# Gathering the column-tiled matmuls of a cross-attention kernel into two runs per head pair

### Which function is being tuned?

```python
hn = layernorm(x)                                  # (2, 256, 256)
q_hk = (hn @ Wq.T).reshape(b, s, H, K)             # H = 16, K = 128
q_big = einsum('bshk,hkq->bshq', q_hk, w_kc_q)     # q = 192
kv_rope = kv_c * cos + rotate_half(kv_c) * sin     # (2, 512, 64)
q_r = einsum('bshq,hqr->bhsr', q_big, W_qr)        # r = 64
k_r = einsum('bld,hdr->bhlr', kv_rope, W_kr)
attn = softmax(einsum('bhsr,bhlr->bhsl', q_r, k_r))
ctx_c = einsum('bhsl,bld->bhsd', attn, kv_rope)    # 64 numbers per head and token
ctx_lat = einsum('bhsd,hkd->bshk', ctx_c, w_kc_kv)
x = x + tanh(g_xattn) * (ctx_lat.reshape(b, s, H * K) @ Wo.T)
x = x + tanh(g_ffn) * moe(layernorm(x))
```

### What was edited?

The context products of a batch (`attend`), which stood in two slots each (3 and 4; 6 and 7), are now made in one slot each: those of the previous pair's second batch in slot 2, behind `fold_r` and `fold_b`, those of the first batch in slot 7. `fold_r` moves from slot 0 to slot 2, `fold_b` from 1 to 2, `fold_f` from 1 to 3, `fold_a` from 2 to 4, the queries from 5 to 6. `fold_f` is one 128-row product with an operand that holds the two heads' blocks on its diagonal and zeros elsewhere (64 more columns in the load of `raw_a`), instead of two products of 64 rows each. In slot 2 the attend stands before the transposes; the order within the other slots is unchanged. ScalarE and VectorE take their copies and splits of these products in other slots to match.

```diff
--- before.py
+++ after.py
@@ -30,7 +30,7 @@
 EP = E // 2
 NP = EP + 1
 W1COLS = 2 * 2 * (R + HK)
-W2COLS = DC + 2 * DIM
+W2COLS = 2 * DC + 2 * DIM
 W3COLS = 2 * (DC + DIM)
 GU = NC * 2 * P
 FW = GU + DIM
@@ -80,7 +80,7 @@
         raw_a = sb("raw_a", [P, W2COLS])
         raw_b = sb("raw_b", [P, W3COLS])
         rT = sb("rT", [P, HK])
-        foldF = sb("foldF", [P, 2, DC])
+        foldF = sb("foldF", [P, 2 * DC])
         A_hi = sb("A_hi", [P, NC, P], F32R)
         A_lo = sb("A_lo", [P, NC, P], F32R)
         Bout_hi = sb("Bout_hi", [P, HP, DIM], F32R)
@@ -360,9 +360,9 @@
                         act.wait_ge(s["small_loaded"], 48)
                         copy(gate_hl[:, :, 0, :], gate_raw[:, :, :], "gate_hi")
                         nc.scalar.activation(gain[:, :], gain_raw[:, :], ACT.Tanh).then_inc(s["gain_done"], 1)
-                    if not first and i in (1, 5):
+                    if not first and i in (0, 4):
                         copy_ctx(t - 1, i // 4)
-                    if i == 6 and not last:
+                    if i == 7 and not last:
                         q_hi(t + 1, 0)
                     exponentials(t, i)
                     if i >= 2:
@@ -374,9 +374,9 @@
                     if last and i in (3, 5):
                         make_pick(i // 2, i // 2)
                     if not last:
-                        if i == 2:
+                        if i == 3:
                             copy_B(t + 1)
-                        if i == 3:
+                        if i == 4:
                             fold_hi(t + 1)
 
             pair(0, True, False)
@@ -479,8 +479,7 @@
 
             def copy_F(t):
                 hold("F_made", t + 1)
-                v.tensor_copy(foldF[:, 0, :], bank[6][:, 0:DC]).then_inc(s["F_copied"], 1)
-                v.tensor_copy(foldF[:, 1, :], bank[7][:, 0:DC]).then_inc(s["F_copied"], 1)
+                v.tensor_copy(foldF[:, :], bank[6][:, 0:2 * DC]).then_inc(s["F_copied"], 1)
 
             def B_split_lo(t):
                 hold("B_hi", t + 1)
@@ -578,18 +577,18 @@
                         q_lo(t, 1)
                     if first and i == 1:
                         K_split_lo(1)
-                    if not first and i in (2, 5):
+                    if not first and i in (1, 4):
                         ctx_split_lo(t - 1, i // 4)
                     if not last:
-                        if i == 0:
+                        if i == 2:
                             copy_rT(t + 1)
-                        if i == 1:
+                        if i == 3:
                             copy_F(t + 1)
-                        if i == 3:
+                        if i == 4:
                             B_split_lo(t + 1)
-                        if i == 4:
+                        if i == 5:
                             fold_lo(t + 1)
-                        if i == 6:
+                        if i == 7:
                             q_lo(t + 1, 0)
                     invert(t, i)
 
@@ -757,19 +756,16 @@
 
                 hold("rT_copied", t + 1)
                 hold("raw_a_loaded", t * 16 + 16)
-                for h in range(2):
-                    last = mm(bank[6 + h][:, 0:DC], rT[R * h:R * h + R, :], raw_a[R * h:R * h + R, 0:DC],
-                              start=True, stop=True)
-                last.then_inc(s["F_made"], 1)
+                mm(bank[6][:, 0:2 * DC], rT[:, :], raw_a[:, 0:2 * DC], start=True, stop=True).then_inc(s["F_made"], 1)
 
             def fold_a(t):
 
-                hold("F_copied", 2 * t + 2)
+                hold("F_copied", t + 1)
                 for h in range(2):
                     for c in range(NC):
-                        at = DC + h * DIM + c * P
+                        at = 2 * DC + h * DIM + c * P
                         last = mm(bank[6][:, c * P + h * DC:c * P + (h + 1) * DC], raw_a[:, at:at + P],
-                                  foldF[:, h, :], start=True, stop=True)
+                                  foldF[:, h * DC:(h + 1) * DC], start=True, stop=True)
                 last.then_inc(s["A_made"], 1)
 
             def fold_b(t, last_copied=True):
@@ -878,30 +874,31 @@
                     if not first or i >= 2:
                         hold("exp_made", t * TILES + i - 1)
                     scores(t, i, first)
-                    if not last and i == 0:
-                        fold_r(t + 1)
+                    if i == 2:
+                        if not last:
+                            fold_r(t + 1)
+                            fold_b(t + 1)
+                        if not first:
+                            attend(t - 1, 1, range(NL))
                     if i >= 2:
                         transposes(t, i - 2, free=not first or i >= 4)
                     elif not first:
                         transposes(t - 1, TILES + i - 2)
                     if not last:
-                        if i == 1:
-                            fold_b(t + 1)
+                        if i == 3:
                             fold_f(t + 1)
-                        if i == 2:
+                        if i == 4:
                             fold_a(t + 1)
-                        if i == 5:
+                        if i == 6:
                             queries(t + 1)
-                    if not first and i in (3, 4):
-                        attend(t - 1, 1, (first_half, second_half)[i - 3])
                     if last and i == 1:
                         project(1, (0, 1, 2))
                     if last and i == 2:
                         project(0, (0, 1, 2))
                     if last and i == 5:
                         project(0, (3, 4, 5, 6))
-                    if i >= 6:
-                        attend(t, 0, (first_half, second_half)[i - 6], free=not first)
+                    if i == 7:
+                        attend(t, 0, range(NL), free=not first)
 
             pair(0, True, False)
             with pe.Fori(1, HP - 1) as t:
@@ -1109,7 +1106,10 @@
     fq = fq.reshape(HP, 2, 2, QH, R + HK).transpose(0, 3, 1, 2, 4).reshape(HP, QH, W1COLS)
 
     by_pair = lambda a: a.reshape(HP, 2, HK, -1).transpose(0, 2, 1, 3).reshape(HP, HK, -1)
-    fa = np.concatenate([Wkr.transpose(0, 2, 1).reshape(HP, P, DC), by_pair(Wq.reshape(H, HK, DIM))], axis=2)
+    kr = np.zeros((HP, 2, R, 2, DC), f32)
+    for h in range(2):
+        kr[:, h, :, h, :] = Wkr.transpose(0, 2, 1).reshape(HP, 2, R, DC)[:, h]
+    fa = np.concatenate([kr.reshape(HP, P, 2 * DC), by_pair(Wq.reshape(H, HK, DIM))], axis=2)
     fb = by_pair(np.concatenate([kckv, Wo.T.reshape(H, HK, DIM)], axis=2))
     by_chunk = lambda a: a.T.reshape(NC, P, -1).transpose(1, 0, 2)
     gate_in = by_chunk(gate)
```

### What did one profiled run look like?

One profiled execution on the slowest core, in us unless ns is written; L12 is line 12 of the kernel. 1 busy time (PEld: TensorE's weight loads), 2 busy tenths in 40 slices (PEclk: granted clock), 3 DMA queues, 4 the chain that ended last, 5 costly groups with the idle time before them and its releaser, 6 DMA issues.

```text
span 306.8 us, 5386 instructions
## 1 busy us (share of the span) xinstructions
PE 293.5 (96%) x1674; PEld 223.6 (73%) x1674; DVE 235.7 (77%) x485; ACT 158.9 (52%) x341; POOL 68.4 (22%) x48
## 2 busy tenths in 40 slices
PE   2898999999999999999999999999999999999994
PEld 2756766667676666677899678888888888888883
DVE  2678878788787878776667987778878788878783
ACT  2458777777777868788537323333223333223311
POOL 0800000000000000024120244434444433444400
PEclk9999999999999999999999999999999999999999
DMA  7932121212120300003110454444554544553101
GB/s 238 329 91 83 41 83 38 81 38 81 37 83 9 110 0 0 0 0 105 51 53 1 116 175 150 152 153 154 163 165 140 161 158 151 166 171 120 37 0 68
DMA packets 14427, 30.33 MB, mean 99 GB/s; under 512 B 2192, under 2 KB 2960, under 8 KB 14416
## 3 DMA queue, kind: packets, MB, share of 16 engines
q1 hardware_dynamic: 14416, 30.19, 32.0%
HBM read 29.52 MB, written 0.66 MB: 98 GB/s over the span
## 4 chain that ended last, share of the span: by engine, by line
PE 88%; DVE 5%; DMA 2%; ACT 2%; POOL 1%; issue 1%; SPq 1%; DVEq 0%; ACTq 0%; POOLq 0%
PE bank L934 29%; PE bank L985 14%; PE bank L852 10%; PE bank L840 9%; PE bank L832 7%; PE bank L833 4%; PE bank L794 4%; PE bank L870 3%; DMA ctx_sb<-in_ctx 2%; PE bank L771 2%; DVE nmax L553 1%; PE bank L752 1%; PE bank L782 1%; ACT prob L329 1%; DVE in_hi L694 1%
## 5 line engine op out<-in xcount | busy, mean ns | idle before, releaser
L252 POOL TENSOR_TENSOR ffn_lo<-ffn_raw,ffn_hi 128x768 fp32r<-128x768 f32 x33 | 61.5, 1863 | 205.9 <-ACT ffn_hi L287 205.9
L424 ACT ACTIVATE probT<-bank 128x512 f32<-128x512 f32 x32 | 19.1, 598 | 80.3 <-PE bank L934 80.3
L329 ACT ACTIVATE prob<-bank,nmax 128x512 f32<-128x512 f32 x64 | 44.1, 689 | 30.3 <-DVE nmax L553 30.1
L934 PE MATMUL bank<-nT_hi,ffn_hi 128*128 128x512 f32 (+1 forms) x144 | 54.5, 378 | 0.0
L934 PE MATMUL bank<-nT_lo,ffn_hi 128*128 128x512 f32 (+1 forms) x144 | 54.2, 376 | 0.0
L934 PE MATMUL bank<-nT_hi,ffn_lo 128*128 128x512 f32 (+1 forms) x144 | 54.2, 376 | 0.0
L553 DVE TENSOR_REDUCE nmax<-bank 128x1 f32<-128x512 f32 x64 | 44.0, 688 | 12.9 <-PE bank L833 11.1
L689 DVE TENSOR_TENSOR prob<-probT 128x512 f32<-128x512 f32 x29 | 45.4, 1566 | 2.1
L840 PE MATMUL bank<-con,prob 128*128 128x128 f32 x256 | 38.8, 274 | 1.0 <-DVE prob L562 1.0
L840 PEld LDWEIGHTS bank<-con,prob 128*128 128x128 f32 x256 | 31.0, 140 | 10.5 <-issue 1.5
L287 ACT ACTIVATE probT<-bank 128x512 f32<-128x512 f32 x64 | 37.8, 590 | 1.1 <-PE bank L840 1.1
(11 more groups left out here) (119 smaller groups left out, 402.5 us busy)
## 6 DMA issues: line engine op xcount, KB each, us to landing
ffn_raw<-in_w_experts SPq DMA_DIRECT2D x33, 384.0 KB, 3.5
probT<-routed SPq DMA_DIRECT2D x60, 128.0 KB, 2.9
raw_b<-in_w_fold_b SPq DMA_DIRECT2D x8, 320.0 KB, 3.1
raw_r<-in_w_fold_r SPq DMA_DIRECT2D x8, 288.0 KB, 2.9
raw_a<-in_w_fold_a SPq DMA_DIRECT2D x8, 288.0 KB, 2.9
x_sb<-in_x SPq DMA_DIRECT2D x2, 256.0 KB, 4.6
result<-fin SPq DMA_DIRECT2D x4, 128.0 KB, 1.8
con<-in_consts SPq DMA_DIRECT2D x1, 352.0 KB, 5.4
```

Of the source, the lines that this page charges most:

```text
L252: nc.gpsimd.tensor_tensor(ffn_lo[slot][:, :], ffn_raw[slot][:, :], ffn_hi[slot][:, :].bitcast(F32), ALU.subtract).then_inc(s["w_lo"], 1)
L329: nc.scalar.activation(prob[i % 4][:, :], bank[i % 2][:, :], ACT.Exp, bias=nmax[:, i:i + 1], accum_out=rsum[:, i:i + 1]).then_inc(s["exp_m ...
L934: last = mm(dst[:, cols], w, y[:, c, cols], start=(n == 0), stop=(n == 3 * NC - 1))
```

### What were the times without the change?

| what | value |
| --- | --- |
| measured time, median of 3 (lowest to highest) | 309.24 us (307.91 to 309.27) |
| span of the profiled execution | 306.8 us |
| PE, PEld busy | 293.5 us (96%), 223.6 us (73%) |
| VectorE, ScalarE, GpSimd busy | 235.7 us (77%), 158.9 us (52%), 68.4 us (22%) |
| granted TensorE clock, all 40 slices of the span | 9 tenths or more (2.4 GHz) |
| chain that ended last, by engine | PE 88%, DVE 5%, the others 2% or less |
| one pair in the attention, row maximum of tile 7 to that of the next pair | from 79.39 us to 95.62 us |
| TensorE from the first instruction of a group to the next group's start | fold_r 97.63 to 98.22, fold_b 99.70 to 100.28, fold_f 100.28 to 100.65, fold_a 101.65 to 102.46, queries 91.37 to 92.85 |
| VectorE in 79.60 to 97.00 us | 13.91 us busy of 17.40 |

### What was predicted before the run?

TensorE was taken to bound the attention, VectorE and ScalarE's chain just behind. Waits of 2.0 us less about 1.0 us saved, written as +0.9 us a pair, gave about +6 us over seven pairs; forecast 314 us, range 305 to 319.

### What happened to the run time?

The kernel now needs 2.2% more time.

The changed kernel took 315.94 us (median of 4 runs, 315.92 to 316.11), the kernel before 309.25 us beside it: a ratio of 1.0218, 95% interval 1.0197 to 1.0239. It is slower by 6.7 us, or 2.2%. The profiled execution has a span of 314.1 us against 306.8 us, at the same granted clock of 9 tenths or more in every slice. TensorE's busy time fell and its share of the chain did too.

What follows compares the result with a forecast made beforehand.

Steps and rivals of the forecast that it cites:

- Saved work: TensorE in the attention: six visits to column tiling a pair become two, plus the one-product F fold, about 1.0 us a pair.
- the visit to column tiling: TensorE's entry into column tiling, with some loss on leaving: estimated to cost 0.15 to 0.25 us for each visit.
- The F fold as one product: F fold on TensorE: one product was to save some 0.2 us a pair.
- Waits: TensorE in slots shorter than the tile chain, with two score banks between: waits of some 2.0 us a pair.
- ahead of the context run in slot 2: Slot 0 to the transposes' copy the context run needs: chain takes about 4.5 us, TensorE has work for 3.7 us.
- normalised probabilities behind row maxima that run late: Slot 3 to the normalisation that slot 6's transposes need: chain takes 5.7 us, TensorE has 4.5 us of work.
- The sum over the kernel: Whole kernel: net +0.9 us a pair, about +6 us over seven pairs; 314 us, as waits partly absorb one another.
- The strongest way to a faster kernel: Attention: a visit costs about 0.4 us, waits stay under 1 us a pair, about 304 us; chance of faster 0.25.

### Why was the prediction right?

It said slower, 314 us within 305 to 319; measured were 315.94 us against 309.25 us. The main cause: TensorE saved 1.26 us of work in each of the six middle pairs and lost 2.05 us in waiting for the chain of row maximum, exponential and reciprocal, because the change left slots (the stretch of TensorE's order from one tile's scores to the next's) that hold nothing but one tile's scores and transposes (about 0.9 us) beside slots of 4.5 and 3 us, while that chain needs 1.6 to 1.8 us a tile and only two score banks lie between. What shows it is the changed kernel with the row maximum cut to 64 of 512 keys, which shortens that chain alone: with the same TensorE program it took 301.46 us, against 307.81 us for the kernel before with the same cut. The change is worth -6.4 us where the chain is short and +6.7 us where it is not. Those two terms are the forecast's own; the total agrees this well partly by luck, as the points on the last pair and on the sum say.

- *Saved work, forecast at about 1.0 us a pair.* Right in kind, low in size: 16.23 us of work without waits became 17.02 - 2.05 = 14.97 us, so 1.26 us. The step that was mis-sized is the visit to column tiling (from full-array products to 64-column products and back), put at 0.15 to 0.25 us. With the context products alone gathered, a visit less saved 0.33 us. What 1.26 us leaves for the r and B folds' two visits, less those two and the F fold's 0.16 us, is about 0.2 us each (an estimate), as forecast. The starts give the 0.33: transposes to context products 0.53 us against 0.35 from transposes to scores (0.18), and one run of sixteen instructions 1.88 us against two of eight at 1.01 each (0.14). The forecast had compared with 0.41 us, the distance behind transposes that themselves follow a tiled run, and so hid a part. The Trainium skill, page "TensorEngine Tiling (Array Packing)", section "Key Properties", says that a change of tiling mode, as against a change of tile, drains TensorE, and has no figure for it. These starts agree with that but do not prove it: from transposes to the A fold, both on the full array, the starts are 0.43 or 0.44 us apart where nothing waits, so a part of the 0.18 may be the kind of product that follows.
- *The F fold as one product, forecast at 0.2 us a pair.* Alone it saved 0.16 us a pair and 1.1 us in all (308.15 us).
- *Waits, forecast at 2.0 us a pair.* Measured 2.05, and near the places forecast: ahead of the context run in slot 2, 1.05 us in two waits (forecast 0.8), and the rest, 1.00 us, for normalised probabilities behind row maxima that run late (forecast 1.2). The second part lies in slots 4 and 6, not in slot 6 alone.
- *The last pair, not costed by itself.* Up to the router's first product it lost 2.14 us. In its slot 2 nine projection instructions and the whole context run now stand together behind a wait of 1.0 us for a copy of transposed probabilities. VectorE idled 2.86 us meanwhile, and later transposes waited 1.25 us for a normalisation. That normalisation took 1.36 us instead of 0.48 us beside GpSimd's first operation on the expert weights. So about 0.9 us (an estimate, 1.36 less 0.48) of the 6.7 us comes from something the forecast did not have.
- *The sum over the kernel.* The forecast's own terms, 2.0 us of waits less 1.0 us of work, give 1.0 us a pair and not the 0.9 it wrote; over seven pairs that is 316 us, and 314 was taken by a discount for waits that absorb one another. The trace has +0.79 us over six pairs, 4.74 us, then the last pair's 2.14 us and 0.41 us behind it. The measured waits are those of the undiscounted sum, the work saved was 0.26 us more, and the last pair cost more than a middle one: the errors nearly cancel. The first pair lost nothing: after its short slots 0 and 1 TensorE waited 1.15 us for the exponential, and the faster rest made up for it.
- *The strongest way to a faster kernel, about 304 us, was a visit of 0.4 us and under 1 us of waits a pair.* The visit came near it for the context products (0.33 us); the waits, 2.05 us, did not.

Which part brings the waits was not forecast. Gathering the context products alone took 312.45 us, with 0.66 us less work and 1.06 us of waits a pair. The folds and queries moved, with the context products left in halves, took 320.66 us, with 0.43 us less work and 2.25 us of waits. So the moves make the larger part of the waits, and waits of the parts do not add up: both together have 2.05 us. The moves of the r, B and A folds and of the queries were not run one by one, so which of them costs most is open.

### What carries over to other kernels?

When several engines walk the same tiles with a ring of two buffers, cost a move on TensorE slot by slot: a slot shorter than the other engines' chain for one tile can make TensorE wait, even if that chain is shorter than TensorE's work on average. Gathering work saves switches and takes filling out of the slots it leaves: here it gained in the kernel whose other chain was short, and lost where the emptied slots made TensorE wait. To test such a cause, shorten the chain in both versions and see whether the order of the two turns round.

### What did the runs show that I had not expected?

A visit to column tiling costs more than the longer distance ahead of it: sixteen context instructions in one run took 1.88 us against 2.02 us for two runs of eight. If each instruction costs the same, that is 0.11 us for one and 0.14 us for each run on top, an estimate from these starts. Two visits that stand together share cost: the r fold took 0.59 us ahead of transposes and 0.48 us (86.16 to 86.64 us) directly ahead of the B fold.

One group can cover another's wait. With half of the context products taken out of slot 7, the scores behind it waited 3.2 us in all for the queries' split. But that was not the main thing: that kernel's middle pairs were 1.03 us longer than those of the changed kernel, 0.83 us of it work for three more visits and 0.2 us waits.

Nor had I expected VectorE's normalisation to depend on GpSimd. In the changed kernel a normalisation of 128x512 that started at 143.45 us, inside GpSimd's operation of 142.70 to 144.52 us, took 1.36 us instead of 0.48; one that started at 149.17 us, inside the operation that ended at 149.41 us, took 0.52 us. With the short maximum it was 1.83 and 0.68 us. All four ended 0.28 or 0.29 us behind the end of GpSimd's operation, while a row maximum inside the first one took 0.69 us as elsewhere. The other way round, GpSimd's operation took 2.09 or 2.10 us instead of 1.82 where a normalisation started 0.08 us ahead of it, as at 140.28 us in the kernel before. GpSimd's spans are rough in the profile, and no run took its operation away, so the cause is not shown.
